# Keys and queries moved to their rows by DMA instead of by selection matrices, and the maxima of a group ended one step later

## The chip, the cores and the metric

The kernel runs on one core of a Trainium2 chip. The time is that of the device, in microseconds, of one launch; the median of several runs counts. Engines: PE (TensorE: matmuls), PEld (its weight loads), DVE (VectorE), ACT (ScalarE), POOL (GpSimd), SP (SyncE, which issues nearly all DMAs).

## What is computed

x is 2048 tokens of 128 values, all in float32, with 16 heads of 8 values. Four blocks follow each other, each added to x:

```python
x = x + causal_attention(layernorm(x), Wq, Wk, Wv, Wo)       # softmax(q k^T * 8**-0.5), lower triangle
x = x + ffn(layernorm(x))
x = x + linear_attention(layernorm(x))                       # elu(q)+1, elu(k)+1, cumulative sums of k x v
x = x + ffn(layernorm(x))                                    # the same weights again

def ffn(x):
    x = x + softmax_attention(layernorm(x) * g + b) @ Wo + bo   # no mask, 16 heads
    t = layernorm(x) * g2 + b2
    ...                                                         # the best of 8 experts, and a dense one, mixed
    return x + ff
```

## The kernel before

The softmax attention runs three times: once causal, then without a mask in each ffn. Every pass is laid out the same way. Queries are cut into four blocks of 512, heads into four quads of four heads; a **group** is one block of queries and one quad, 16 groups in all. A **step** is one tile of 128 keys of a group: PE makes four score tiles of 128 keys by 512 queries, one per head (`pe_scores`), ACT takes their exponentials (`act_exp`), PE multiplies them with the values one step later (`pe_values`). A causal group has 4, 8, 12 or 16 steps (by its block), an unmasked one 16.

The softmax needs each query's largest score first. It is found by a second calculation the other way round, queries on the partitions: a **unit** is 128 queries by up to 512 keys for one pair of heads (`pe_unit`), which DVE reduces to maxima (`dve_unit`). When the last unit of a group is reduced, DVE joins its parts (`dve_maxima`), POOL splits the negated maxima into three bf16 terms with four small operations (`pool_minus`), PE turns them onto rows (`pe_rows`), ACT copies them (`act_rows`) and SP sends them with two DMAs into three rows of the queries (`sp_rows`). The keys have ones in those rows, so the scores come out with the maximum taken off. `pe_scores` waits for both DMAs at a group's first step.

To keep float32 accuracy with bf16 matmuls, keys and queries are each split into three bf16 parts (`PA`: first, second, third), and six products of parts are wanted (`Q_PARTS`, `K_PARTS`), so a head's keys and queries take 6 x 8 = 48 rows, at half a set of partitions per head: row 0 or 64 on. They get there by **spreads**: a job is one of keys or queries, one pair of heads and one chunk of 512 tokens. `pe_spread` multiplies the three parts with selection matrices (`SEL`, which lie in W2's place and are made by POOL in `pool_selections`), three matmuls a job; `act_spread` copies the sum from PSUM to `KT` or `QT` and adds the ones (`KONE`) for keys. There are 64 jobs a pass, sent in pairs (`duos`) except for a few early ones. The score banks 4, 5 and 7 are shared in rotation by scores, spreads, row turns and context turns; `bank_free` waits for the one before.

Every engine has its own written-out order, made from `attention_schedule`: steps are counted from `begin` (negative: only maxima and spreads) to the last. Units are placed at an even rate so that a group's last one stands more than GAP steps ahead of its first step; a spread goes out in each negative step and then every second step (up to step 12 unmasked, 42 causal), and units wait for theirs. A group's turn onto rows stands two steps ahead of its first step.

SP's queue in the causal pass is: inputs (x, the weights), constants' halves, a zero fill of a DRAM buffer from QT's place, the other weights, then the 16 groups' rows. In the unmasked passes it is the rows, and W2 after the last spread (its place held the selections). In the second unmasked pass and in the preparation of linear attention the selections are made anew and W2 is loaded again.

Of the kernel before, what the change touches and what calls it, by code (L numbers as in the profile page):

```python
# [12 lines left out]
P = 128  # L13
# [23 lines left out]
GAP = 4  # L37
# [3 lines left out]
SLOT_ROW = (0, 8, 16, 24, 40, 48)  # L41
MROW = 32
# [3 lines left out]
def attention_schedule(causal):  # L46

# [31 lines left out]
    early = [[(w, pair, c) for w in range(2 if c == 0 else 1) for pair in range(2)]  # L80
             for c in range(1 if causal else CHUNKS)]
    if causal:
        rest = [(w, pair, c) for c in range(CHUNKS) for g in range(QUADS) for w in range(2) for pair in (2 * g, 2 * g + 1)]
    else:
        rest = [(0, pair, c) for g in range(QUADS) for c in range(CHUNKS) for pair in (2 * g, 2 * g + 1)]
        rest += [(1, pair, c) for c in range(CHUNKS) for pair in range(PAIRS)]
        rest = sorted(rest, key=lambda j: (j[2] if j[0] else 0, j[1] // 2))
    rest = [j for j in rest if not any(j in e for e in early)]
    duos = []
    while rest:  # L90
        one = rest.pop(0)
        two = next((j for j in rest if j[1] // 2 != one[1] // 2), rest[0])
        rest.remove(two)
        duos.append((one, two))

    def spread_step(d):
        return begin + d if d < -begin else 2 * (d + begin)

    spread = {j: spread_step(d) for d, duo in enumerate(duos) for j in duo}
    for k, (i, tt, pair, part, width, diagonal) in enumerate(units):  # L100
        b, g = groups[i]
        own = [spread.get((w, 2 * g + pair, c), begin - 1) for w, c in ((0, part), (1, b))]
        at[k] = max(at[k - 1:k] + [at[k]] + [o + 1 for o in own])
        assert at[k] < start[i] - GAP
    tail = at[-1] + 1
    sched, sent = [], 0
# [11 lines left out]
    assert sent == len(duos)  # L118
# [5 lines left out]
    return keys, groups, start, steps, units, early, duos, sched, hand, tail  # L124

def build(nc, x, a_wq, a_wk, a_wv, a_wo, l_wqkv, l_bqkv, l_wo, l_bo, ln1_g, ln1_b, f_wqkv, f_bqkv,
# [62 lines left out]
    SEL = W2S[:, 0:3 * PAIRS * P].bitcast(BF16)  # L190
    KONE = sb("KONE", 1)
# [16 lines left out]
    s_slots, s_sel, s_late = sem("slots_zeroed"), sem("selections_made"), sem("late_constants_made")  # L208
    RAW = arena(0, 4 * D)
    B1R = arena(512, P)  # L210
    MQK = arena(18432, P, BF16)
    ZERO = QT[:, :].bitcast(F32)[:, 0:SLOT_TILES * D]
    n_first, n_rest = 4 + 2, 4 + 2 + 4 + 4 + 3 + 2
    n_cst = 6
    n_sel = 1 + 12
    s_w1, s_w2 = sem("w1_loaded"), sem("w2_loaded")
    W1S = QT[:, :].bitcast(F32)[:, 0:EXPERTS * FFN]
    w2v = W2S[:, :].rearrange("p (e c d) -> p e c d", c=FC, d=D)

    def sp_inputs(sp):  # L220
# [3 lines left out]
        for i, w in enumerate((a_wq, a_wk, a_wv, a_wo)):  # L224
            sp.dma_start(RAW[:, D * i:D * i + D], w).then_inc(s_first, 16)
# [9 lines left out]
        loads = [(LW[:, 0:3 * D], l_wqkv), (LW[:, 3 * D:4 * D], l_wo), (FW[:, 0:3 * D], f_wqkv), (FW[:, 3 * D:4 * D], f_wo)]  # L235
        loads += [(LB[:, 0:3 * D], l_bqkv.partition_broadcast(P)), (LB[:, 3 * D:4 * D], l_bo.partition_broadcast(P))]
        loads += [(FBV[:, :], f_bqkv[2 * D:3 * D].rearrange("(p o) -> p o", o=1)), (FBO[:, :], f_bo.partition_broadcast(P)),
                  (FBQ[:, 0:1], f_bqkv[D:2 * D].rearrange("(p o) -> p o", o=1)),
                  (FBQ[:, 1:2], f_bqkv[0:D].rearrange("(p o) -> p o", o=1))]
# [5 lines left out]
        for dst, src in loads:  # L245
            sp.dma_start(dst, src).then_inc(s_in, 16)
# [18 lines left out]
    def pool_selections(pool, done):  # L265
        pool.memset(SEL, 0.0).then_inc(s_sel, 1)
        pool.wait_ge(s_sel, done + 1)
        sel = SEL.rearrange("p (w k j e c) -> p w k j e c", w=2, k=3, j=PAIRS, e=2)
        one = IDF[:, :].rearrange("p (j e d) -> p j e d", j=PAIRS, e=2)
        for w, parts in enumerate((K_PARTS, Q_PARTS)):  # L270
            for slot, part in enumerate(parts):
                row = SLOT_ROW[slot]
                pool.tensor_copy(sel[:, w, part, :, :, row:row + DH], one).then_inc(s_sel, 1)
# [51 lines left out]
    def prepare_linear():  # L325
# [12 lines left out]
        with nc.Block() as block:  # L338
            @block.gpsimd
            def _(pool):  # L340
                norm_pool(pool, s, 1)
                pool_selections(pool, n_sel)
# [172 lines left out]
    def attention(causal, tag=None):  # L515
        s = phase_sems("attention", ("st", "mv", "ve", "rstd", "xh", "turned", "xt", "qk", "a0", "r1", "a1", "a2k", "a2q", "vp", "vt", "u",
                                     "filled", "drained", "score", "max", "part", "minus", "rows", "pv", "kept", "rcp", "done", "masked", "bv", "bvo", "bo", "uve", "ur",
                                     *(f"g_{n}" for n in HAND), *(f"h_{n}" for n in HAND)))
        keys, groups, start, steps, units, early, duos, sched, hand, tail = attention_schedule(causal)
# [21 lines left out]
        sel_ = SEL.rearrange("p (w k j c) -> p w k j c", w=2, k=3, j=PAIRS)  # L541
# [16 lines left out]
        for c, jobs in enumerate(early):  # L558
            for j in jobs:
                place[j] = next_entry()  # L560
        for st, e in sched:
            if st == tail + 1:
                last_in[3] = -1
            for kind, i in e["jobs"]:
# [1093 lines left out]
```

## Time and profile before

| | us |
|---|---|
| median of 3 runs | 2324.13 |
| lowest and highest | 2323.51, 2328.43 |
| the profiled execution | 2321.88 |
| its span, first to last instruction | 2320.2 |
| PE busy | 2103.8 (91%) |
| DVE busy | 1812.4 (78%) |
| ACT busy | 1705.0 (73%) |
| POOL busy | 318.7 (14%) |

In the span, the causal pass takes about 0 to 503, the first unmasked one 508 to 1217, its experts to 1347, linear attention to 1456, the second unmasked pass 1460 to 2178, its experts to the end. How to read it: a matmul's end is modelled and records overlap, so a PE that is nearly always busy need not be at its peak. Idle time counts only on the engine that the others wait for. Busy time is an average over stages with different limits, so each pass is read for itself, its beginning apart from its steps.

### The profile page before, as it was taken

How to read it: one execution, taken by the hardware profiler on the slowest of the kernel's cores; microseconds unless marked ns; L12 is line 12 of the kernel's file. 1: busy time of each engine (PE TensorE's matmuls, PEld its weight loads, DVE VectorE, ACT ScalarE, POOL GpSimd, SP SyncE). 2: the span in 40 equal slices, each digit the busy share in tenths (PEclk: the TensorE clock that was granted, in tenths of full speed). 3: DMA queues.
4: the chain of work that ended last, by engine and by line, in shares of the span. 5: the costliest groups of instructions: out<-in, count | busy, mean ns of one | idle time of the engine just before them, and what ended most of it. 6: DMA issues, size and time to landing. Idle time of an engine off the chain costs nothing. (4 is left out here: it accounts for less than half of the span.)

```text
span 2320.2 us, 38099 instructions
## 1 busy us (share of the span) xinstructions
PE 2103.8 (91%) x14223; PEld 721.9 (31%) x14223; DVE 1812.4 (78%) x2237; ACT 1705.0 (73%) x3432; POOL 318.7 (14%) x579
## 2 busy tenths in 40 slices
PE   5899899979999999999997958799999999999886
PEld 3332222233222222222226834422222222222375
DVE  6667898728799999999933469588999999998233
ACT  4677788875888888888892523568888888888643
POOL 3211110124000000000003164410000000000122
PEclk9999999999999999999997979899999999999888
DMA  2000000000001000000011100000100000001011
GB/s 68 2 2 2 2 2 1 2 1 1 1 1 42 1 2 1 1 1 1 1 37 50 34 12 1 1 1 1 42 1 2 1 1 1 1 1 36 7 56 54
DMA packets 39203, 27.75 MB, mean 12 GB/s; under 512 B 5005, under 2 KB 35706, under 8 KB 39034
## 3 DMA queue, kind: packets, MB, share of 16 engines
q1 hardware_dynamic: 36986, 21.28, 3.2%
q0 software_dynamic: 2048, 4.20, 0.6%
q8 instruction: 109, 1.79, 0.3%
q14 instruction: 60, 0.49, 0.1%
HBM read 16.88 MB, written 7.86 MB: 11 GB/s over the span
## 5 line engine op out<-in xcount | busy, mean ns | idle before, releaser
L844 DVE TENSOR_REDUCE MX<-PS 128x2 f32<-128x1024 f32 (+2 forms) x1344 | 1526.0, 1181 | 152.5 <-PE PS L772 102.5
L899 ACT ACTIVATE AR<-PS 128x512 f32<-128x512 f32 (+2 forms) x2688 | 1346.9, 592 | 170.9 <-PE PS L792 169.7
L772 PE MATMUL PS<-KT,QT 64*128 64x512 bf16 (+3 forms) x2688 | 836.6, 377 | 30.8 <-DVE MX L844 25.0
L792 PE MATMUL PS<-QT,KT 64*128 64x512 bf16 (+2 forms) x2688 | 802.2, 374 | 57.5 <-ACT AR L899 13.0
L805 PE MATMUL PS<-AR,V 128*9 128x512 f32 (+3 forms) x5376 | 682.5, 579 | 5.4 <-ACT AR L899 2.7
L792 PEld LDWEIGHTS PS<-QT,KT 64*128 64x128 bf16 x2688 | 203.8, 94 | 798.7 <-ACT AR L899 632.2
L772 PEld LDWEIGHTS PS<-KT,QT 64*128 64x128 bf16 x2688 | 191.2, 93 | 257.7 <-DVE MX L844 229.5
L712 PE MATMUL PS<-AR,W2S 128*128 128x512 bf16 x576 | 140.5, 381 | 2.3 <-DVE AR L687 1.6
L805 PEld LDWEIGHTS PS<-AR,V 128*9 128x9 f32 x5376 | 80.1, 88 | 159.3 <-issue 134.6
L863 POOL CAST MP<-NM 128x16 bf16<-128x16 f32 x48 | 9.5, 197 | 769.9 <-DVE NM L851 763.1
L890 POOL TENSOR_TENSOR XH<-AR,RC 128x128 f32<-128x128 f32 x48 | 19.4, 405 | 663.0 <-PE PS L792 563.8
L725 ACT ACTIVATE KT<-PS,KONE 128x512 bf16<-128x512 f32 x96 | 61.8, 684 | 59.6 <-PE PS L712 59.5
L723 ACT CAST QT<-PS 128x512 bf16<-128x512 f32 x96 | 52.4, 587 | 47.7 <-PE PS L712 47.6
L1426 ACT ACTIVATE AR<-PS,AR 128x128 f32<-128x128 f32 x192 | 54.3, 371 | 40.7 <-PE PS L1478 40.7
L712 PEld LDWEIGHTS PS<-AR,W2S 128*128 128x128 bf16 x576 | 49.2, 98 | 82.2 <-ACT AR L899 20.4
L875 POOL TENSOR_SCALAR_AFFINE_SELECT AR<-AR 128x512 f32<-128x512 f32 x64 | 40.6, 634 | 188.6 <-ACT AR L899 188.6
L882 DVE RECIPROCAL RC<-AR 128x16 f32<-128x16 f32 x48 | 11.7, 244 | 69.8 <-ACT AR L912 69.8
L1478 PE MATMUL PS<-AR 128*128 (+1 forms) x384 | 53.4, 284 | 5.4 <-DVE AR L1363 3.5
L1595 ACT COPY AR<-PS 128x512 f32<-128x512 f32 (+1 forms) x48 | 21.4, 481 | 45.4 <-PE PS L1586 38.3
L775 PE MATMUL PS<-MQK,ID 64*128 64x128 bf16 x512 | 53.7, 216 | 0.0
L1363 DVE COPY AR<-QT 128x512 f32 x48 | 20.5, 427 | 41.0 <-PE PS L1478 39.3
L1486 PE MATMUL PS<-AR 128*128 128x128 f32 x384 | 50.1, 275 | 0.0
(202 smaller groups left out, 1429.3 us busy)
## 6 DMA issues: line engine op xcount, KB each, us to landing
W2S<-in_L_ffn_W_dram SPq DMA_DIRECT2D x16, 256.0 KB, 4.5
QT<-in_L_ffn_W_dram SPq DMA_DIRECT2D x2, 2048.0 KB, 8.1
AR<-slot_in_dram SPq DMA_DIRECT2D x12, 256.0 KB, 4.1
slot_out_dram<-AR SPq DMA_DIRECT2D x48, 64.0 KB, 1.5
slot_in_dram<-QT SPq DMA_DIRECT2D x1, 1536.0 KB, 7.5
QT<-AR SPq DMA_DIRECT2D x96, 6.0 KB
X<-in_L_attn_a_x_dram SPq DMA_DIRECT2D x4, 256.0 KB, 3.8
out_dram<-X SPq DMA_DIRECT2D x1, 1024.0 KB, 5.1
```

Source lines behind the costliest of these rows:

```text
L712: ins = pe.matmul(bank(bank_of[place[j]]), sel_[:, w, k, pair, :], PA[w][k][:, chunk(c)], start=k == 0, stop=k == 2)
L723: act.copy(dst, src).then_inc(s["drained"], 1)
L725: act.activation(dst, src, ACT.Identity, bias=KONE[:, 0:1]).then_inc(s["drained"], 1)
L772: ins = pe.matmul(dst, q, k, start=True, stop=not diagonal)
L775: ins = pe.matmul(dst[:, width - P:width], ID2[r, P * m:P * m + P], MQK2[r, P * m:P * m + P], start=False, stop=m == 1)
L792: pe.matmul(dst[:, lo:CHUNK], k, q, start=True, stop=True).then_inc(s["filled"], 1)
L805: ins = pe.matmul(ACC[32 * h:32 * h + E1, lo:CHUNK], v1_[:, kt, QUAD * g + h, :], pr[:, h, lo:CHUNK], start=kt == 0, stop=kt == keys[b] - 1)
L844: dve.tensor_reduce(mx_[:, i % 2, tt, 2 * pair:2 * pair + 2, part], src, AX.X, ALU.max).then_inc(s["max"], 1)
L899: act.activation(dst, bank(bank_of[n])[:, lo:CHUNK], ACT.Exp, scale=SCALE).then_inc(s["drained"], 1)
L1426: ins = act.activation(HTS[i][:, P * f:P * f + P], HB[i][:, P * f:P * f + P], ACT.Gelu, bias=B1C[i][:, f:f + 1])
L1478: ins = pe.matmul(HB[i][:, P * f:P * f + P], W1C[i][:, P * f:P * f + P], XTS[:, bass.ds(j * P, P)], start=True, stop=True)
L1486: ins = pe.matmul(YB[i][:, 0:D], HTS[i][:, P * f:P * f + P], W2C[i][:, P * f:P * f + P], start=f == 0, stop=f == FC - 1)
```

## The change

- The spreads go: `pe_spread`, `act_spread`, `SEL`, `pool_selections` (in the causal pass and in the preparation of linear attention) and `KONE`. The weights of q and k are loaded (or, for the ffn, copied once by POOL in `pool_by_half`) with their columns re-ordered, so that the even heads of all pairs come out on partitions 0 to 63 and the odd ones on 64 to 127, eight partitions of pairs for each of the eight values.
- In their place SP copies parts to rows: `sp_batch` issues 12 DMAs per job, each from 64 partitions of a part into 8 rows of `KT` or `QT` for all eight pairs (64 pieces of 1 KB for a chunk). The causal pass has four batches of 24 (keys and queries of a chunk), the first two ahead of group 0's rows, the third behind them, the fourth behind group 1's. An unmasked pass has a batch of 24 (chunk 0), three of 12 (keys of chunks 1 to 3), all ahead of group 0's rows, and one of 12 (queries of chunks 1 to 3) behind them.
- `sp_key_ones` writes the ones with two DMAs a pass from a row of ones (`ONER`), ahead of the batches.
- `pe_unit` waits for the batches that it reads, instead of for a drained bank. Rows used are 48 for the maxima and 51 for the scores, instead of 64.
- W2 is loaded once, in the causal pass behind group 4's rows.
- GAP is 3 instead of 4: a group's last unit stands four steps ahead of its first step instead of five, and `begin` is one step later.

```diff
-GAP = 4
+GAP = 3
...
-        while sent < min(st - begin + 1 if st < 0 else -begin + st // 2 + 1, len(duos)):
-            e["jobs"].append(("spread", sent))
-            sent += 1
...
+        sp.dma_start(FRAW, f_wqkv[:, 0:2 * D]).then_inc(s_first, 16)
...
-    def pool_selections(pool, done):
-        pool.memset(SEL, 0.0).then_inc(s_sel, 1)
...
+    def pool_by_half(pool):
+        pool.wait_ge(s_first, 16 * n_first)
+        for i in range(2):
+            pool.tensor_copy(FW[:, D * i:D * i + D].rearrange("p (e d j) -> p e d j", e=2, d=DH),
+                             FRAW[:, D * i:D * i + D].rearrange("p (j e d) -> p e d j", e=2, d=DH)).then_inc(s_fw, 1)
...
+        if causal:
+            batches = [[(w, CHUNK * c, CHUNK * c + CHUNK) for w in range(2)] for c in range(CHUNKS)]
+        else:
+            batches = [[(0, CHUNK * c, CHUNK * c + CHUNK)] for c in range(CHUNKS)]
+            batches[0].append((1, 0, CHUNK))
+            batches.append([(1, CHUNK, T)])
...
+        def sp_batch(sp, n):
+            last_chunk = max(t1 for w, t0, t1 in batches[n]) // CHUNK - 1
+            sp.wait_ge(s["a1"], 2 * last_chunk + 2)
+            sp.wait_ge(s["a2k"], last_chunk + 1)
+            sp.wait_ge(s["a2q"], last_chunk + 1)
+            for w, t0, t1 in batches[n]:
+                for m, part in enumerate((K_PARTS, Q_PARTS)[w]):
+                    for e in range(2):
+                        row = SLOT * e + DH * m
+                        sp.dma_start(KQ[w][row:row + DH, :, t0:t1], PA[w][part][SLOT * e:SLOT * e + SLOT, t0:t1]).then_inc(s[f"spread{n}"], 16)
...
+                sp_key_ones(sp)
+                ahead = 2 if causal else CHUNKS
+                for n in range(ahead):
+                    sp_batch(sp, n)
                 for i in range(n_groups):
                     sp_rows(sp, i)
-                    if not causal and i == QUADS - 1:
-                        sp.wait_ge(s["drained"], place[duos[-1][1]] + 1)
+                    if ahead + i < len(batches):
+                        sp_batch(sp, ahead + i)
+                    if causal and i == QUADS:
                         sp_second_weights(sp)
```

## Rows read from the trace of the kernel before

**Rows 1.** The page's costliest groups: line, engine, operation, count, busy, mean, idle before.
```profile
L712 PE MATMUL PS<-AR,W2S 128*128 128x512 bf16 x576 | 140.5, 381 | 2.3 <-DVE AR L687 1.6
L725 ACT ACTIVATE KT<-PS,KONE 128x512 bf16<-128x512 f32 x96 | 61.8, 684 | 59.6 <-PE PS L712 59.5
```

**Rows 2.** Busy time of each engine in three stretches, then clock and DMA.
```profile
577.00:630.00 53.00, 49.30 (x304) 12.66 (x306) 40.28 (x36) 41.66 (x82) 0.83 (x4) 1.00 0.00 1
630.00:669.00 39.00, 38.06 (x264) 8.65 (x260) 37.48 (x35) 34.18 (x67) 1.24 (x5) 1.00 0.00 1
123.00:152.00 29.00, 25.37 (x202) 8.38 (x199) 18.84 (x22) 20.32 (x45) 4.58 (x13) 1.00 0.00 1
```

**Rows 3.** Timeline (start, duration, instruction), beginning of the first unmasked pass.
```profile
516.33 1.15 POOL L692 TENSOR_TENSOR AR<-AR 128x512 bf16<-128x512 f32 x1 [7.58 <-ACT AR L682]
...
533.25 1.23 DVE L844 TENSOR_REDUCE MX<-PS 128x2 f32<-128x1024 f32 x1 [1.97 <-PE PS L772]
534.98 35.51 DVE L844 TENSOR_REDUCE MX<-PS 128x2 f32<-128x1024 f32 x31 [0.50 <-PE PS L772]
...
571.65 0.22 POOL L869 TENSOR_TENSOR MP<-NM,MP 128x16 bf16<-128x16 f32 x1
...
581.14 1.11 ACT L899 ACTIVATE AR<-PS 128x512 f32<-128x512 f32 x2
...
630.28 2.07 ACT L899 ACTIVATE AR<-PS 128x512 f32<-128x512 f32 x4 [0.31 <-PE PS L792]
```

**Rows 4.** Timeline around group 2's turn onto rows, first unmasked pass.
```profile
659.30 0.39 PE L792 MATMUL PS<-QT,KT 64*128 64x512 bf16 x1
...
661.12 0.22 POOL L869 TENSOR_TENSOR MP<-NM,MP 128x16 bf16<-128x16 f32 x1
...
661.68 0.39 PE L792 MATMUL PS<-QT,KT 64*128 64x512 bf16 x1
...
663.94 0.39 PE L815 MATMUL PS<-IDB,MP 128*12 128x128 bf16 x4
```

**Rows 5.** Timeline of SP's queue: rows of causal groups 12 and 13.
```profile
343.41 1.48 SPq L830 DMA_DIRECT2D QT<-AR  x2
...
382.22 1.48 SPq L830 DMA_DIRECT2D QT<-AR  x2
```

**Rows 6.** Timeline of SP's queue at the kernel's beginning.
```profile
5.96 2.50 SPq L232 DMA_DIRECT2D ID<-IDB  x4
...
24.29 0.26 SPq L246 DMA_DIRECT2D B2S<-in_L_ffn_rb_dram  x1
```

**Rows 7.** DMA issues: count, KB of each, median us from issue to landing.
```profile
QT<-in_L_ffn_W_dram SPq DMA_DIRECT2D x2, 2048.0 KB, 8.1
...
ID<-IDB SPq DMA_DIRECT2D x4, 16.0 KB, 1.8
```

**Rows 8.** Timeline of the causal pass: normalisation, chunk 0, groups 0, 2 and 12.
```profile
10.24 1.12 DVE L624 TENSOR_SCALAR XH<-X,MV,RSTD 128x128 f32<-128x128 f32 x4 [0.41 <-POOL RSTD L618]
...
11.45 5.21 POOL L266 MEMSET W2S<- 128x6144 bf16 x1
...
12.47 4.88 DVE L624 TENSOR_SCALAR XH<-X,MV,RSTD 128x128 f32<-128x128 f32 x4
...
28.38 1.15 POOL L692 TENSOR_TENSOR AR<-AR 128x512 bf16<-128x512 f32 x1 [2.47 <-ACT AR L682]
...
68.56 2.06 ACT L899 ACTIVATE AR<-PS 128x512 f32<-128x512 f32 x4
...
95.59 1.08 ACT L899 ACTIVATE AR<-PS 128x512 f32<-128x512 f32 x2
...
347.21 2.31 ACT L899 ACTIVATE AR<-PS 128x512 f32<-128x512 f32 x4 [0.81 <-PE PS L792]
```

**Rows 9.** Busy times of two stretches before the first unmasked pass; clock third from last.
```profile
504.00:510.00 6.00, 1.19 (x5) 1.20 (x6) 0.29 (x1) 0.00 (x0) 0.62 (x2) 0.50 0.00 1
510.00:514.00 4.00, 4.00 (x12) 2.06 (x11) 0.75 (x1) 1.53 (x3) 0.00 (x0) 0.57 0.00 0
```

More of the change, by code:

```diff
@@ L78, in attention_schedule @@
         corner = to
[L80 to L104, printed above, removed]
+    assert all(at[k] < start[u[0]] - GAP for k, u in enumerate(units))
     tail = at[-1] + 1
-    sched, sent = [], 0
+    sched = []
     for st in range(begin, len(steps) + 5):
         e = {"units": [k for k in range(len(units)) if at[k] == st], "jobs": []}
-        while sent < min(st - begin + 1 if st < 0 else -begin + st // 2 + 1, len(duos)):
-            e["jobs"].append(("spread", sent))
-            sent += 1
         for i, (b, g) in enumerate(groups):
@@ L123, in attention_schedule @@
         hand[tail + 1 + k] = op or ("", 0)
-    return keys, groups, start, steps, units, early, duos, sched, hand, tail
+    return keys, groups, start, steps, units, sched, hand, tail
 def build(nc, x, a_wq, a_wk, a_wv, a_wo, l_wqkv, l_bqkv, l_wo, l_bo, ln1_g, ln1_b, f_wqkv, f_bqkv,
@@ L515, in attention @@
     def attention(causal, tag=None):
-        s = phase_sems("attention", ("st", "mv", "ve", "rstd", "xh", "turned", "xt", "qk", "a0", "r1", "a1", "a2k", "a2q", "vp", "vt", "u",
+        s = phase_sems("attention", (*(f"spread{n}" for n in range(5)), "st", "mv", "ve", "rstd", "xh", "turned", "xt", "qk", "a0", "r1", "a1", "a2k", "a2q", "vp", "vt", "u",
                                      "filled", "drained", "score", "max", "part", "minus", "rows", "pv", "kept", "rcp", "done", "masked", "bv", "bvo", "bo", "uve", "ur",
                                      *(f"g_{n}" for n in HAND), *(f"h_{n}" for n in HAND)))
-        keys, groups, start, steps, units, early, duos, sched, hand, tail = attention_schedule(causal)
+        keys, groups, start, steps, units, sched, hand, tail = attention_schedule(causal)
         n_steps, n_groups = len(steps), len(groups)
@@ L563, in attention @@
                 last_in[3] = -1
-            for kind, i in e["jobs"]:
-                for j in duos[i] if kind == "spread" else ((kind, i),):
-                    place[j] = next_entry()
+            for job in e["jobs"]:
+                place[job] = next_entry()
             if 0 <= st < n_steps:
@@ L696, in act_values @@
             if causal:
[L697 removed]
+                act.wait_ge(s_ones, 3)
             dst = v1_[:, CT * c:CT * c + CT, :, 0:DH]
             act.copy(dst, bank(c % 2).rearrange("p (t h d) -> p t h d", h=H, d=DH)).then_inc(s["vt"], 1)
[L701 to L714 removed]
@@ L716, in act_spread @@
-        def act_spread(act, j):
-            w, pair, c = j
-            act.wait_ge(s["filled"], place[j] + 1)
-            if causal:
-                act.wait_ge(s_slots, 16)
-            dst, src = KQ[w][:, pair, chunk(c)], bank(bank_of[place[j]])
-            if w:
-                act.copy(dst, src).then_inc(s["drained"], 1)
-            else:
-                act.activation(dst, src, ACT.Identity, bias=KONE[:, 0:1]).then_inc(s["drained"], 1)
+        if causal:
[4 more added lines that the diff above has]
+            batches.append([(1, CHUNK, T)])
@@ new lines, in attention, with batch_of @@
+        n_batch = [16 * 2 * TERMS * len(jobs) + (32 if n == 0 else 0) for n, jobs in enumerate(batches)]
+        def batch_of(w, c):
+            return next(n for n, jobs in enumerate(batches) for v, t0, t1 in jobs if v == w and t0 <= CHUNK * c < t1)
+        def sp_batch(sp, n):
[8 more added lines that the diff above has]
+                        sp.dma_start(KQ[w][row:row + DH, :, t0:t1], PA[w][part][SLOT * e:SLOT * e + SLOT, t0:t1]).then_inc(s[f"spread{n}"], 16)
@@ L727, in pool_residual, with sp_key_ones @@
+        def sp_key_ones(sp):
+            for e in range(2):
+                row = SLOT * e + MROW
+                sp.dma_start(kt_[row:row + 3, :, :].rearrange("r j (c t) -> r (j c) t", t=CHUNK),
+                             ONER[:, :].unsqueeze(1).to_broadcast([3, PAIRS * CHUNKS, CHUNK])).then_inc(s["spread0"], 16)
         def pool_residual(pool):
@@ L760, in pe_unit @@
                     pe.wait_ge(s["max"], u - 1)
-                need = 1 + max(place[0, 2 * g + pair, part], place[1, 2 * g + pair, b])
-                if need > spread_seen[0]:
-                    spread_seen[0] = need
-                    pe.wait_ge(s["drained"], need)
+                for n in sorted({batch_of(0, part), batch_of(1, b)} - spread_seen):
+                    spread_seen.add(n)
+                    pe.wait_ge(s[f"spread{n}"], n_batch[n])
                 if diagonal and u < 8:
@@ L895, in act_exp @@
             act.wait_ge(s["filled"], n + 1)
+            if causal and st == 1 and h == 0:
+                act.wait_ge(s_fw, 2)
             if h == 0 and st >= RP:
@@ L939, in _ @@
                     pool_rstd(pool, c)
-                    if causal and c == 1:
-                        pool_selections(pool, 0)
                 for c in range(CHUNKS):
```

98 lines of the change are left out of this document (30 added, 68 removed).

## The prediction

> **What bounds the kernel now.** I read the page first, then the busy times by stretch, then the timelines around each attention's start. Attention fills most of the span: one causal pass, two without a mask, and each begins with a ramp in which only maxima are made. The page's costliest groups name what the change removes: 576 matmuls that spread keys and queries over selection matrices, and 192 evacuations of them on ScalarE (96 for keys are shown, 96 for queries cost about the same) [rows 1]. The stretches tell what they are worth where they stand [rows 2]. Without spreads (630 to 669) VectorE is busy 37.5 of 39 us and is the bound. While group 0's steps still carry spreads (577 to 630) it has 40.3 of 53, and in the causal pass at 123 to 152 only 18.8 of 29: there nobody is full, because a spread puts a chain PE, ScalarE, PE into one bank rotation. So a removed pair of spreads gives back more than its matmuls there, and nothing where VectorE is the bound.
>
> **Part 1: the spreads go (unmasked passes).** Group 0's first exponential is at 581.14, group 1's at 630.28 [rows 3]: 49.1 us for 16 steps. A step without spreads is 2.38 us (659.30 to 661.68) [rows 4]; the hand-off between groups adds to it. I get a clean group from two causal ones of 16 steps without spreads: their rows are sent at 343.41 and 382.22, 38.8 us apart [rows 5], of which four steps are narrower; the unmasked group is then about 39.3. Gain 49.1 - 39.3 = 9.8 us a pass.
>
> **Part 2: DMAs in their place (unmasked passes).** Batch 0 is 24 DMAs, batches 1 to 3 are 12 each, all on SyncE's queue ahead of group 0's rows; 60 in a line. None like them is in the trace. The nearest is the pair that moves a group's rows, also SBUF to SBUF and into a three-dimensional target: 1.48 us for two and the gap of 0.04 between them, so a pitch of 0.76 [rows 5]. The other SBUF copies take 2.50 for four, a pitch of 0.64 [rows 6]. I take 0.76 and keep 0.64 and, for 64 pieces instead of 6, 0.90 as an estimated upper end. Landing: 1.8 us after an issue of 0.6, so 1.2 after its end [rows 7]. The data don't limit: 2,048 KB land in 8.1 us [rows 7], so 64 KB are 0.26 us of transfer.
 No row here shows the count. The sum would be the same by it.
>
> Chunk 0's last part is ready at 516.33 + 1.15 = 517.5 [rows 3]. Batch 0: 24 x 0.76 = 18.2, so issued at 535.7, landed 536.9, first reduction about 537.3 instead of 533.25: 4 us later. All 60 are issued at 563.1 and landed at 564.3; VectorE wants the fourth part after 24 units. A unit takes (534.98 + 35.51 - 533.25) / 32 = 1.16 us [rows 3], so that is 565.2: just in time. Group 0's maxima then end at 574.6 instead of 570.5. From there: PoolE 1.4 (to 571.87) [rows 3], transposes 0.4, ScalarE's copy 0.6, two rows DMAs 1.5, landing 1.2, scores 0.6, together 5.7: first exponential 580.3 against 581.14, -0.8 us. (Before, this part took 10.6 us, since PE ran 8 units and spreads in it.) One pass: -0.8 - 9.8 = -10.6; two: -21.2. Queries 1 to 3 (12 more DMAs) go behind group 0's rows and are wanted four groups later: nothing.
>
> **Part 3: GAP 3.** The maxima of a group end one step later in the order, its turn onto rows stays two steps ahead. PoolE ends its four operations at 661.12 + 0.22 = 661.34, PE's turn starts at 663.94 [rows 4]: 2.60 us. One step later leaves 0.22. In causal groups of 16 steps a mask now stands ahead of these operations on PoolE, behind the exponentials of the same step, and the next mask behind them; there too I leave the wait at about zero. Behind PE's turn wait stand that step's scores, behind these ScalarE and, over the banks, VectorE, so a shortfall is paid in full: 48 groups x 0.3 us would be 14 us. The gain is already in part 2: six units instead of eight stand between group 0's maxima and its first step, 2 x 1.16 = 2.3 us on the bound engine.
>
> **Part 4: the causal pass.** Here the order on SyncE decides. Its loads end at 24.29 + 0.26 = 24.55 [rows 6]; one load more (0.47) and two DMAs of ones (1.5) make 26.5. Chunk 0's last part is ready at 28.38 + 1.15 = 29.5 [rows 8]. PoolE's memset of the selections, 5.21 us from 11.45, lies beside four normalisations of 4.88 us that take 1.12 otherwise [rows 8]: up to 3.8 us come back, so 25.8 to 29.5, and SyncE is free at 26.5; I start batch 0 at 27.0. Each of the four batches is 24 DMAs, 18.2 us, each pair of rows 1.5: batch 0 to 45.2, batch 1 to 63.5, group 0's rows to 65.0, batch 2 to 83.3, group 1's to 84.8, batch 3 to 103.0, group 2's to 104.5, landed 105.7. Group 0 can begin at 66.8 (68.56 before), group 1 at 86.6, group 2 at 106.3, where before it began at 95.59 [rows 8]. So the rows of groups 1 and 2 wait behind keys that nobody wants yet: +10.7 us by group 2.
> After that the spreads are missing. A clean group of 16 steps takes 38.8; 12 full steps of 2.38 leave 10.3 for the four narrow ones and the hand-off. So groups of 4, 8 and 12 steps take 10.3, 19.8 and 29.3. From group 2 to group 12: 2 x 10.3 + 4 x 19.8 + 4 x 29.3 = 217.0, so group 12 begins at 323.3 instead of 347.21 [rows 8]: -23.9.
> By the same section of the Trainium skill the two re-ordered loads of Wq and Wk (slowest dimension 2) would use two engines instead of sixteen. If chunk 0 were late by that and batch 0 began at 29.5, the causal gain would be 2.5 us smaller.
> VectorE's own work is spread by the planner at 2.2 us a step, below the step. Later groups had no spreads and stay.
>
> **Part 5: the rest.** PoolE's selections also go from the preparation of linear attention (0 to -3.8 us by the same pair of rows; other engines' work lies beside it, I take 0), the second load of W2 goes (it landed beside steps, wanted only by the experts: 0), the halves re-ordered on PoolE are two copies before step 1 (0). TensorE: while it idled at 504 to 510 the granted clock was 0.50, 1.2 of 2.4 GHz, and 0.57 in the four busy microseconds after [rows 9]. The waits for batch 0 and for the rows of groups 1 and 2 make such idle stretches: half of 4 us in each of the two causal stalls, nothing where VectorE is behind anyway: +4 (0 to 10).
>
> Sum: -21.2 - 23.9 + 4 = -41.1 us. The profiled execution has 2321.88 us, 1.7 more than its span; the median of the three runs is 2324.13. So 2280.8 for a profiled one and 2283.0 for the median.
>
> **The rivals.**
> *Cheap issue.* Issue costs 0.64 as in the plain SBUF copies. The causal chain has 102 DMAs up to group 2's rows: 102 x 0.12 = 12.2 us earlier. Batch 0 of an unmasked pass comes 2.9 us earlier and VectorE follows. -41.1 - 12.2 - 5.8 - 2 (less cold clock) = -61: 2263. For it: those copies too have 64 pieces. Against: their target is flat.
> *Slow DMAs make the kernel slower.* The price per DMA is in no row of this shape. Above 0.77 an unmasked pass is led by the queue: 60 x the excess; the causal one pays 102 x the excess. At 0.90 the kernel stands at -41.1 + 14.3 + 2 x 7.7 = -11: 2313. It becomes slower from 0.95; at 1.1 it is +34.7 + 2 x 19.7 - 41.1 = +33: 2357. Place: the queue ahead of the rows of groups 0 to 2. For it: 64 pieces into 8 partitions. Against: a copy with 64 pieces is among those at 0.63.
> *The order of the maxima costs.* PoolE's end comes 0.3 us late in all 48 groups, +14 us, with the rest as forecast: 2297. Against it stand the 0.22 us above.
> *It does nothing:* the spreads were hidden. Then 577 to 630 would look like 630 to 669; it doesn't, and I leave this 2 in 100.
>
> **How the numbers follow.** Forecast (0.70 to 0.82 us a DMA, no wait from GAP), 2270 to 2296: 0.50. Cheap issue: 0.22. Order of the maxima: 0.08. DMAs between 0.82 and 0.95, 2296 to 2322: 0.10. Slower: 0.08. Nothing: 0.02. The range goes from 2260 to 2308. A measurement of this kernel tells about 0.2%, 4.6 us, from no change. Faster by more: 0.50 + 0.22 + 0.08 + 0.08 = 0.88; the same 0.04; slower 0.08.
>
> **What would show it.** After: no matmuls on W2S in attention; batch DMAs on SyncE at a pitch of 0.76; in the causal pass group 0 at 67, group 1 at 87, group 2 at 106, then groups of 10, 20 and 29 us; unmasked, the first reduction 20 us after chunk 0's last part, 5.7 us from group 0's last maximum to its first exponential, and group 0 as long as group 1. PE's turns shouldn't wait for PoolE. Wrong it would be if VectorE waits at every part of the keys (the queue leads), if the causal groups 4 to 7 stay at 26 us, or if groups grow beyond 39.3.

## The result, and the profile after

The changed kernel takes 2314.7 us (median of 9 runs, 2301.1 to 2320.0) against 2324.1 (9 runs, 2321.0 to 2328.4) for the kernel before: a ratio of 0.9945, 95% interval 0.9931 to 0.9958 (this ratio, here and below, is estimated from all the runs; the two medians alone would give 0.9960). It is faster, by 9.4 us instead of the 41 foretold, and outside the range of 2260 to 2308. The profiled execution has 2315.43 us for a span of 2313.7; the sum had 2280.8 for it.

The spreads of [rows 1] are gone from the page's groups; in their place stand, among its DMA issues (count, KB each):

```profile
KT<-AR SPq DMA_DIRECT2D x144, 64.0 KB
QT<-AR SPq DMA_DIRECT2D x72, 64.0 KB
QT<-AR SPq DMA_DIRECT2D x24, 192.0 KB
```

First SyncE's queue in the causal pass of the changed kernel (start, duration, instruction; x12 is the number of DMAs). L689 issues keys and queries, L694 the ones, L799 a group's rows.

```profile
25.94 1.76 SPq L694 DMA_DIRECT2D KT<-ONER  x2
27.82 13.70 SPq L689 DMA_DIRECT2D KT<-AR  x12
41.56 8.09 SPq L689 DMA_DIRECT2D QT<-AR  x12
49.77 8.58 SPq L689 DMA_DIRECT2D KT<-AR  x12
...
66.55 1.60 SPq L799 DMA_DIRECT2D QT<-AR  x2
68.27 8.18 SPq L689 DMA_DIRECT2D KT<-AR  x12
76.49 8.09 SPq L689 DMA_DIRECT2D QT<-AR  x12
84.63 1.58 SPq L799 DMA_DIRECT2D QT<-AR  x2
86.32 8.18 SPq L689 DMA_DIRECT2D KT<-AR  x12
94.54 8.09 SPq L689 DMA_DIRECT2D QT<-AR  x12
103.06 17.93 SPq L799 DMA_DIRECT2D QT<-AR  x4
```

A DMA costs 8.09 / 12 = 0.67 us of issue, less than the 0.76 of [rows 5]; of those listed only the first twelve, right behind the ones, took clearly more, 1.14 each. The rows of group 1 were sent at 84.63, close to the 83.3 of the forecast. But they did not arrive; this is the timeline of PE and ScalarE at that place (in brackets the idle time before, and what ended it):

```profile
94.05 0.58 PE L761 MATMUL PS<-QT,KT 51*128 51x512 bf16 x1 [11.12 <-DMA QT<-AR]
...
94.67 2.13 ACT L870 ACTIVATE AR<-PS 128x512 f32<-128x512 f32 x4 [11.97 <-PE PS L761]
```

PE waited 11.12 us for a DMA that was issued in 1.58 from 84.63, so it landed some 8 us after its issue. What was ahead of it shows in the stretches (engines' busy times; the last three numbers are the granted clock, the share of 16 DMA engines' time, GB/s):

```profile
42.00:58.00 16.00, 4.50 (x46) 2.35 (x48) 4.33 (x7) 0.00 (x0) 0.00 (x0) 0.50 0.39 95
70.00:85.00 15.00, 11.83 (x110) 4.64 (x106) 10.60 (x14) 6.64 (x17) 3.92 (x11) 0.71 0.56 73
522.00:547.00 25.00, 5.44 (x20) 0.95 (x20) 9.26 (x9) 0.00 (x0) 20.27 (x20) 0.51 0.58 70
1495.00:1520.00 25.00, 11.02 (x38) 1.94 (x38) 19.63 (x18) 0.00 (x0) 14.40 (x14) 0.50 0.57 98
```

At 0.67 us a DMA of 64 KB the issue feeds 65.5 KB / 0.67 us = 97 GB/s. From 42 to 58 that is what moves, at a DMA share of 0.39. From 70 to 85 and from 522 to 547 only 70 to 73 GB/s move, at a higher share, 0.56 to 0.58: the transfers lag behind the issue, a backlog grows, and a small DMA behind it waits. 65.5 / 70 = 0.94 us a DMA is the true price there, not 0.67. The same kind of DMA thus had three rates in one execution: 95 GB/s at a share of 0.39, 98 at 0.57, 70 to 73 at 0.56 to 0.58.

The first unmasked pass, answering to [rows 3], on SyncE's queue, on VectorE and on ScalarE:

```profile
509.87 8.22 SPq L689 DMA_DIRECT2D KT<-AR  x12
518.13 8.09 SPq L689 DMA_DIRECT2D QT<-AR  x12
```
```profile
535.59 9.14 DVE L813 TENSOR_REDUCE MX<-PS 128x2 f32<-128x1024 f32 x8 [14.47 <-PE PS L741]
546.89 9.14 DVE L813 TENSOR_REDUCE MX<-PS 128x2 f32<-128x1024 f32 x8 [2.16 <-PE PS L741]
558.19 9.14 DVE L813 TENSOR_REDUCE MX<-PS 128x2 f32<-128x1024 f32 x8 [2.16 <-PE PS L741]
569.36 9.14 DVE L813 TENSOR_REDUCE MX<-PS 128x2 f32<-128x1024 f32 x8 [2.03 <-PE PS L741]
```
```profile
585.18 2.57 ACT L870 ACTIVATE AR<-PS 128x512 f32<-128x512 f32 x5 [3.49 <-PE PS L761]
...
625.93 2.06 ACT L870 ACTIVATE AR<-PS 128x512 f32<-128x512 f32 x4 [0.31 <-PE PS L761]
```

Batch 0 was all issued at 526.2, the first reduction began only at 535.59, and VectorE stood still for 2.1 us ahead of each further part of the keys: just what the prediction had named as the sign that the queue leads. In the second unmasked pass the same queue moved 98 GB/s and nothing of the kind shows between the reductions:

```profile
1500.37 36.28 DVE L813 TENSOR_REDUCE MX<-PS 128x2 f32<-128x1024 f32 x32 [12.39 <-PE PS L741]
```

The turn onto rows of group 2, answering to [rows 4]:

```profile
659.14 0.22 POOL L838 TENSOR_TENSOR MP<-NM,MP 128x16 bf16<-128x16 f32 x1
659.58 0.39 PE L784 MATMUL PS<-IDB,MP 128*12 128x128 bf16 x4
```

PoolE ends at 659.36, PE's first matmul of the turn starts at 659.58: the 0.22 us foretold, in the middle groups of both unmasked passes, and groups stay 39.3 us apart. It is the whole slack: the weight load ahead of that matmul starts at 659.41, 0.05 us behind PoolE's end.

### The profile page after: what moved, and what is told of

It reads as the page before. It is cut to its first block and busy times, and to the rows that moved or that the text cites. A ratio compares the mean times of both kernels' runs of the same rounds, so it can differ in the third digit from the quotient of the medians.

```text
span 2313.7 us, 36674 instructions
## 1 busy us (share of the span) xinstructions
PE 2008.8 (87%) x13647; PEld 678.7 (29%) x13647; DVE 1804.2 (78%) x2235; ACT 1601.1 (69%) x3240; POOL 303.4 (13%) x555
## 3 DMA queue, kind: packets, MB, share of 16 engines
q0 software_dynamic: 2048, 4.20, 0.6%
## 5 line engine op out<-in xcount | busy, mean ns | idle before, releaser
L741 PE MATMUL PS<-KT,QT 48*128 48x512 bf16 (+3 forms) x2688 | 857.0, 396 | 118.6 <-DVE MX L813 60.8
L761 PE MATMUL PS<-QT,KT 51*128 51x512 bf16 (+2 forms) x2688 | 805.0, 379 | 61.0 <-DMA QT<-AR 18.4
L761 PEld LDWEIGHTS PS<-QT,KT 51*128 51x128 bf16 x2688 | 204.2, 95 | 798.5 <-ACT AR L870 648.5
L741 PEld LDWEIGHTS PS<-KT,QT 48*128 48x128 bf16 x2688 | 188.6, 94 | 366.1 <-DVE MX L813 299.4
L792 ACT COPY AR<-PS 12x512 bf16<-12x512 bf16 x48 | 27.5, 574 | 157.5 <-PE PS L784 157.5
L883 ACT COPY AR<-PS 128x512 f32<-128x512 f32 x48 | 28.1, 585 | 36.6 <-PE PS L806 36.6
L1439 PEld LDWEIGHTS PS<-AR 128*128 128x128 f32 x384 | 49.5, 203 | 11.5 <-issue 8.1
L1556 ACT COPY AR<-PS 128x512 f32<-128x512 f32 (+1 forms) x48 | 21.4, 481 | 44.8 <-PE PS L1547 38.1
L1230 POOL DMA_INDIRECT AR<-slot_out_dram,AR x32 | 30.4, 951 | 138.4 <-DMA slot_out_dram<-AR 129.3
```

The costliest lines, as they stand in the source:

```text
L741: ins = pe.matmul(dst, q, k, start=True, stop=not diagonal)
L761: pe.matmul(dst[:, lo:CHUNK], k, q, start=True, stop=True).then_inc(s["filled"], 1)
L883: act.copy(CN[i % 2], bank(bank_of[n])).then_inc(s["drained"], 1)
L1230: pool.indirect_dma_start(out=YG[:, P * t:P * t + P], out_offset=None, in_=ys, in_offset=bass.IndirectOffsetOnAxis(ap=IDX[:, t:t + 1], axi ...
L1439: ins = pe.matmul(HB[i][:, P * f:P * f + P], W1C[i][:, P * f:P * f + P], XTS[:, bass.ds(j * P, P)], start=True, stop=True)
```

## The experiments

What is disputed: whether the transfers are slow because of where they write, whether the order of SyncE's queue costs the causal pass its gain, what GAP is worth, and what the ones do. Each median is beside that of the kernel before on the same chip, 2322.8 to 2325.0, and the ratios are against it; an absolute difference between two kernels that were not timed side by side carries the microsecond or two by which those medians differ.

**Rows six apart.** A DMA writes its 8 rows at a distance of 6 instead of side by side; the row of a term and element is 6e + m instead of 8m + e, for keys and queries alike, so the products are the same. Count, bytes, pieces and issue stay.

```diff
-    row = SLOT * e + DH * m
-    sp.dma_start(KQ[w][row:row + DH, :, t0:t1], ...)
+    row = SLOT * e + m
+    sp.dma_start(KQ[w][row:row + MROW:TERMS, :, t0:t1], ...)
```

> The changed kernel, only that a batch DMA writes rows 0, 6, 12 ... 42 of a half (plus the number of the term) instead of eight adjacent rows. Same number of DMAs, same pieces of 1 KB, same sources, same result. Theory A (the place written is the limit: eight adjacent rows take the pieces at 70 to 98 GB/s): pieces of 1 KB fall from 131 and 93 ns to under 70, the batches of an unmasked pass are paced by SyncE at 0.68 us, the first reduction of the first unmasked pass comes 8 us earlier and its ramp takes 36 us instead of 43, the second pass gains 4 to 5 us, the causal one 1 to 3: 2291 to 2297 against 2315. Theory B (a copy is run by too few DMA engines, wherever it writes): nothing changes, 2310 to 2318. Theory C (SyncE's issue is the limit): nothing changes either.

Measured: 2291.1 (2288.2 to 2293.5), ratio 0.9842 (0.9825 to 0.9858). Two of the same stretches, then batch 0's first DMAs and VectorE's first reductions in the first unmasked pass:

```profile
70.00:85.00 15.00, 10.98 (x104) 4.36 (x103) 9.91 (x13) 6.64 (x17) 4.21 (x12) 0.73 0.35 98
...
522.00:547.00 25.00, 12.94 (x44) 2.25 (x44) 23.11 (x21) 0.00 (x0) 15.86 (x16) 0.50 0.34 96
```
```profile
505.17 8.21 SPq L689 DMA_DIRECT2D KT<-AR  x12
...
523.89 2.36 DVE L813 TENSOR_REDUCE MX<-PS 128x2 f32<-128x1024 f32 x2 [7.46 <-PE PS L741]
```

The same bytes now move at the issue's rate at 0.34 to 0.35 of the engines' time instead of 0.56 to 0.58. Batch 0, issued from 505.17, is in use 18.7 us later (25.7 in the changed kernel; 19.8 was forecast), and VectorE is busy 23.1 of 25 us. In the causal pass group 1 began at 88.21 instead of 94.67, with its rows sent at 84.71 as before (84.63). Only the place written was changed: it is what slowed the transfers, and it cost 23.6 us.

The packets say how. From 522 to 530, in the changed kernel and then with the rows six apart:

```profile
DMA packets 607, 0.56 MB, mean 70 GB/s; under 512 B 64, under 2 KB 607, under 8 KB 607
...
DMA packets 838, 0.76 MB, mean 96 GB/s; under 512 B 92, under 2 KB 838, under 8 KB 838
```

At shares of 0.583 and 0.340 of 16 engines over 8 us, the 543 and 746 pieces of 1 KB took an estimated 0.14 and 0.06 us each (share x 16 x 8 us / pieces). So it is the single piece that is slower, not the number of engines: in both there is one small packet to about eight pieces.

**Rows two apart.** Two terms interleaved, so 8 rows lie within 15.

```diff
+    row = SLOT * e + 2 * DH * (m // 2) + m % 2
+    sp.dma_start(KQ[w][row:row + 2 * DH:2, :, t0:t1], ...)
```

> The changed kernel with the rows of one DMA 2 apart (two terms interleaved, so the 8 rows span 15) instead of side by side or 6 apart: number of DMAs, bytes, pieces and issue are the same. If the place of the rows sets the rate, and what counts is how many neighbours they share, this lies between: twice the span gives up to twice the 70 GB/s of the pass before, so the issue (96 GB/s) is the limit again and the time is 2291 to 2296. If only rows far apart (6 or more) help, it stays at 2308 to 2315. If the gain with rows 6 apart had come from elsewhere (the layout of the matmul's rows), the transfer share in the second pass stays at 0.58 at 70 GB/s here.

Measured: 2291.2 (2288.9 to 2292.4), ratio 0.985 (0.9833 to 0.9866). The stretch in the first unmasked pass:

```profile
522.00:547.00 25.00, 12.52 (x42) 2.14 (x42) 22.18 (x20) 0.00 (x0) 16.64 (x17) 0.50 0.34 96
```

Two apart is as good as six. No row shows ports, and the rule alone doesn't say why the same form moved 70 GB/s in one pass and 98 in the next. That stays open. The changed kernel's times spread over 19 us (9 runs), those with the rows six apart over 5 (4 runs).

**GAP back to 4**, in the changed kernel, then GAP 3 in the kernel before, then GAP 4 with the rows six apart.

```diff
-GAP = 3
+GAP = 4
```

> The changed kernel with GAP back at 4. If the later maxima cost nothing and save two units in each ramp, as forecast: two units of 1.16 us more ahead of the first step of each unmasked pass, less one step with units at its end: +1.5 to +2.3 us a pass, +3 to +5 in all. If the missing slack of 0.22 us costs waits, this kernel is the faster one, by up to 14 us.

Measured: 2326.7 (10 runs, 2314.9 to 2329.9), ratio 0.9991 (0.9976 to 1.0007).

> The kernel before with GAP 3 and nothing else: the spreads by matmul stay. By the forecast -3 to -7 us (one step of ramp less in each pass); by the rival that PoolE's splitting comes late, +2 to +14 us.

Measured: 2322.9 (10 runs, 2320.9 to 2328.3), ratio 0.9988 (0.9977 to 0.9999).

> The kernel with rows 6 apart alone (2291.1), with GAP back at 4. Forecast for GAP: 2.3 us in each of three passes, so 2298 here. The same step back in the changed kernel cost 12.0 us (2326.7 against 2314.7), 10.2 of it in the causal pass. If that was the order of the reductions (they are laid one step earlier and so run more unevenly), it shows here too: 2301 to 2305. If it came from the slow transfers, which met other steps, it is gone here: 2296 to 2299.

Measured: 2298.3 (2297.2 to 2301.8), ratio 0.9895 (0.9878 to 0.9913).

GAP 3 is worth 7.2 us with the rows apart (9.4 if each kernel is taken against its own kernel before), about as worked out (three passes of 2.3): the first exponential comes 2.2 us earlier in the causal pass (70.14 against 72.38). It is worth 12.0 in the changed kernel, whose times (up to 2320.0) overlap with those of its GAP 4 (from 2314.9), and 2 in the kernel before. The part beyond 7 to 9 us was seen only with the slow transfers. In the kernel before the first unmasked pass's first exponential came 4.0 us earlier but group 0 took 51.1 us and not 49.1: I read it as the maxima that no longer stand ahead of it running in its steps, which the spreads already filled. Timeline of ScalarE there, first exponentials of groups 0 and 1:

```profile
577.17 2.09 ACT L899 ACTIVATE AR<-PS 128x512 f32<-128x512 f32 x4
...
628.25 2.07 ACT L899 ACTIVATE AR<-PS 128x512 f32<-128x512 f32 x4 [0.31 <-PE PS L792]
```

**Rows first in the causal pass.** Batches 2 and 3 behind the rows of groups 3 and 4 instead of 0 and 1.

```diff
-    if ahead + i < len(batches):
-        sp_batch(sp, ahead + i)
+    late = {3: 2, 4: 3} if causal else {0: 4}
+    if i in late:
+        sp_batch(sp, late[i])
```

> The changed kernel with the third and fourth batch of the causal pass behind the rows of groups 3 and 4 instead of behind those of groups 0 and 1. If the queue of SyncE is what holds groups 1 and 2 (begin 94.7 and 113.3), group 1 begins near 82 and group 2 near 92, and the kernel gains 16 to 22 us: 2293 to 2299. If VectorE or cold PE holds them, under 5 us.

Measured: 2314.2 (2313.4 to 2318.5), ratio 0.9951 (0.9933 to 0.9968): nothing. By the expectation's words that would speak for VectorE or a cold PE, but the trace speaks for the queue. Group 3 began at 104.2 instead of 123.4; a little later the same wait stood in the timeline of SyncE and PE, twice:

```profile
118.24 1.58 SPq L799 DMA_DIRECT2D QT<-AR  x2
...
127.76 0.58 PE L761 MATMUL PS<-QT,KT 51*128 51x512 bf16 x1 [12.49 <-DMA QT<-AR]
...
136.29 14.41 SPq L226 DMA_DIRECT2D W2S<-in_L_ffn_W_dram  x8
...
151.60 1.62 SPq L799 DMA_DIRECT2D QT<-AR  x2
...
155.13 0.58 PE L761 MATMUL PS<-QT,KT 51*128 51x512 bf16 x1 [5.50 <-DMA QT<-AR]
```

The rows of group 4, ready at 111.05, were issued at 118.24 behind 24 DMAs and landed 9.5 us later behind their data. Group 4 still began 6.5 us earlier than in the changed kernel (128.4 against 134.9). That went at group 5: its rows were ready at 146.4 and stood behind the loads of the second weights, which took 14.4 us to issue right behind the backlog (5.2 in the changed kernel), and it began at 155.8 against 155.2. A batch of 16 us doesn't fit between rows that are 10 us apart at either place that was tried.

**Halves.** One half of 12 DMAs behind each of the rows of groups 1 to 4; the second weights behind rows 8 instead of rows 4.

```diff
+    if causal and 1 <= i <= 4:
+        sp_batch(sp, 2 + (i - 1) // 2, [(i - 1) % 2])
+    elif not causal and i == 0:
+        sp_batch(sp, 4)
-    if causal and i == QUADS:
+    if causal and i == 2 * QUADS:
         sp_second_weights(sp)
```

> The changed kernel, rows of 8 left side by side, but in the causal pass batches 2 and 3 are cut in halves of 12 DMAs and one half is issued behind the rows of groups 1, 2, 3 and 4 each (before: a whole batch behind rows 0 and rows 1); the loads of the second weights move behind rows 8. Placing whole batches behind rows 3 and 4 put group 3 at 104.2 us instead of 123.4, but then rows 4 waited for 24 DMAs and group 4 began at 128.4. If that queue is the cause, halves of 8.2 us of issue (11 us of transfer at 70 GB/s) fit nearly into the 10 us of a group: groups 1, 2 at 83.4 and 94 to 97, group 4 at 115 to 121 instead of 134.8, the causal pass ends 8 to 14 us earlier, the median at 2301 to 2307. If VectorE's reductions are what the causal pass waits for, the groups 1 to 4 start earlier but group 12 still starts at 337 or later, and the time stays at 2312 to 2316.

Measured: 2296.3 (2285.6 to 2301.0), ratio 0.9863 (0.9831 to 0.9896): 18.4 us less than the changed kernel, more than expected. Groups 1, 2 and 4 began at 83.7, 95.9 and 121.9, and the causal pass ended at 476.0 instead of 491.5. How much of it the weights' new place gave wasn't parted from the halves. Still the backlog holds rows up (PE waited 2.5 us for group 3's rows); with the rows six apart as well it goes.

> Both: the rows written by one DMA lie 6 apart, and the causal batches are cut in halves as in the other kernel. With the rows 6 apart a half lands within its 8.2 us of issue, below the 10 us of a group. If the two causes add up, the time is 2291.1 less 8 to 15 us: 2276 to 2283. If VectorE is the bound of the causal pass once the first groups are past, it stays at 2288 to 2292.

Measured: 2278.5 (2277.4 to 2280.7), ratio 0.9798 (0.9781 to 0.9814). The two causes nearly add up: 23.6 + 18.4 = 42.0 alone, 36.2 together. Groups 1, 2 and 4 begin at 83.1, 95.4 and 116.9.

**The ones.** Two DMAs fill the rows of ones. First they were put ahead of the loads of the halves, 19 us earlier (6.79 instead of 25.94), in the changed kernel.

```diff
         sp.dma_start(FRAW, f_wqkv[:, 0:2 * D]).then_inc(s_first, 16)
+        sp.wait_ge(s_ones, 3)
+        sp_key_ones(sp)
```

> The changed kernel with one thing moved: the two DMAs that write the rows of ones into the key tile are issued right behind the first weights (some 10 us earlier in SyncE's queue) and not ahead of batch 0. In the changed kernel the first 12 DMAs of batch 0 took 13.70 us to issue, the next 12 only 8.09. If the ones' own transfers hold the queue back, the first 12 now take 8.1 to 8.6 us, the first reduction comes 5 us earlier (48 instead of 53.0), and the median falls from 2314.7 to 2308 to 2311 (the gain in the causal pass alone). If the slow start of batch 0 has another cause (the weights' loads still landing), the pitch stays at 1.14 us and the time stays within 2 us of 2314.7. The unmasked passes stay as they are under both.

Measured: 2318.2 (10 runs, 2297.8 to 2325.0), ratio 0.9959 (0.9936 to 0.9982): not faster than the changed kernel. SyncE's queue:

```profile
6.79 1.76 SPq L695 DMA_DIRECT2D KT<-ONER  x2
8.59 7.83 SPq L208 DMA_DIRECT2D ID<-IDB  x4
...
33.31 8.52 SPq L690 DMA_DIRECT2D KT<-AR  x12
```

The twelve behind the loads are back at 0.71 us each, so the ones had held them; now they hold the four copies behind them (7.83 us, 2.50 in [rows 6]), and batch 0 begins 5.5 us later. The rival that the weights' loads held the twelve is out: here these loads stand right ahead of them. Then they were put behind batch 0, in all passes, in the kernel with rows six apart and halves; they count towards group 0's rows.

```diff
-                sp_key_ones(sp)
                 for n in range(ahead):
                     sp_batch(sp, n)
+                    if n == 0:
+                        sp_key_ones(sp)
```

> The kernel with rows 6 apart and halves (2278.5), and the two DMAs of the rows of ones issued behind batch 0 and not ahead of it (they count towards the rows of the first group, since only the exponentials' products read them). Issued ahead of other work they held it up both times: batch 0's first 12 DMAs took 13.70 us, and, put earlier, the four loads behind them 7.83 us. Chunk 0's parts are ready at 25.0 us. If the ones were the cause, batch 0 is issued from 26.0 to 42.6 and not from 27.8 to 49.7, the first reduction comes at 45 and not at 52.0, and the causal pass and the median fall by 6 to 7: 2271 to 2273. If the transfers of the second loads are what slows batch 0, its first 12 DMAs still take 12 us or more, and only the 1.8 us of the ones' issue is won: 2276 to 2278.

Measured: 2290.1 (2288.9 to 2291.8), ratio 0.9853 (0.9837 to 0.987): 11.6 slower. Batch 0 was issued from 26.01 to 42.4, the first causal reduction came at 44.8, both as expected, but the first exponential at 70.0, for rows 0, ready at 58.4, stood behind batch 1. And in the unmasked passes, where SyncE used to send the ones while it waited for chunk 0 anyway, they now slowed 36 DMAs that VectorE needs, by 5.7 us in each pass. SyncE's queue, first unmasked pass:

```profile
508.51 30.14 SPq L689 DMA_DIRECT2D KT<-AR  x36
```

Those 36 took 24.48 us with the ones ahead. **Two queues**, on top of it: ScalarE issues the last 6 DMAs of batch 0.

```diff
+                sp_batch(sp, 0, [0])
+                sp_batch(sp, 0, [1], range(0, 3))
...
+                sp_batch(act, 0, [1], range(3, TERMS))
```

> As the kernel with the ones behind batch 0, and of batch 0's 24 DMAs the last 6 (half of the queries) are issued by ScalarE, at the end of its work on the chunks, and 18 by SyncE. With the rows 6 apart the transfers took 0.34 of the queues' engines at 96 GB/s, so the issue (0.68 us each) should be what is left. Then batch 0 is there up to 6 x 0.68 = 4.1 us earlier in each pass; in the unmasked passes ScalarE has its last copy only some 5 us before SyncE would be done, so 1 to 4 us: together 6 to 11 us less than the other, 2261 to 2266. If the transfers are the limit, or VectorE's own work comes later than batch 0 anyway, it is the same within 2 us.

Measured: 2288.8 (2283.7 to 2289.9), ratio 0.9842 (0.9823 to 0.9861): 1.3 us, within the spread. In the third pass ScalarE had issued its six at 1463.8, but PE waited for batch 0 until 1472.44 (timeline of PE):

```profile
1472.44 1.04 PE L741 MATMUL PS<-KT,QT 48*128 48x512 bf16 x4 [15.57 <-DMA QT<-AR]
```

PE's start at 1472.44 is 25.1 us after the first DMA of batch 0 was issued (1447.38); with one queue it was 18.4 (1449.43 to 1467.87). So the second queue brought batch 0 later, not sooner. Meanwhile, from 1460.10, SyncE had issued the ones and keys of batch 1. I read it as the same engines serving both queues, so that the second issuer opens no second path for the data; it wasn't tried without the ones. The Trainium skill ("DMA: Bandwidth & Descriptors", section "Issuing engines are not separate DMA queues") says that DMAs of all issuing engines run on the same 16 engines and interleave, so a second issuer saves only issue time; the trace agrees as far as the second issuer gained no more than 1.3 us.

**Rows 0 ahead of batch 1's queries.** Rows six apart and halves as before; in the causal pass alone the order is: batch 0, ones, keys of batch 1, rows 0, then one half behind each of rows 0 to 4.

```diff
+                if causal:
+                    sp_batch(sp, 0)
+                    sp_key_ones(sp)
+                    sp_batch(sp, 1, [0])
...
+                    if causal and i <= 4:
+                        sp_batch(sp, 1 + (i + 1) // 2, [(i + 1) % 2])
```

> Rows 6 apart and halves (2278.5), the unmasked passes as there (ones first, while SyncE waits anyway), and in the causal pass: batch 0, the ones, the keys of batch 1, rows 0, the queries of batch 1, rows 1, then the halves of batches 2 and 3 behind rows 1 to 4. With the ones behind batch 0 in all passes the first reduction of the causal pass came 7 us earlier (44.8), but rows 0, ready at 58.4, stood behind batch 1 until 66.5 and the first exponential stayed at 70.0; and in the two unmasked passes the ones moved into the queue's busy time and cost 12 to 13 us in all. If the order of the queue is the whole cause, the first exponential now comes at 62 to 63, the unmasked ramps are back at 43.0 us, and the median is 2271 to 2274. If group 1 or the reductions of group 4 now wait for batch 1's queries instead, the causal pass ends where it did (472.5) and the time is 2277 to 2281.

Measured: 2270.8 (2269.7 to 2272.7), ratio 0.9771 (0.9754 to 0.9787). It beats both kernels, and the time is 0.2 us below what the order of the queue alone foretold (2271 to 2274). SyncE's queue, and ScalarE's first exponential at 62.63 instead of 69.9:

```profile
42.48 1.64 SPq L694 DMA_DIRECT2D KT<-ONER  x2
44.24 14.18 SPq L689 DMA_DIRECT2D KT<-AR  x12
58.46 1.58 SPq L799 DMA_DIRECT2D QT<-AR  x2
60.17 8.16 SPq L689 DMA_DIRECT2D QT<-AR  x12
70.74 1.57 SPq L799 DMA_DIRECT2D QT<-AR  x2
72.42 8.16 SPq L689 DMA_DIRECT2D KT<-AR  x12
```
```profile
62.63 0.60 ACT L870 ACTIVATE AR<-PS 128x512 f32<-128x512 f32 x1 [4.22 <-PE PS L761]
```

## Why the prediction was wrong, by its own steps

The profiled execution missed the sum by 2315.4 - 2280.8 = 34.6 us: 15.2 in the causal pass (it ended 8.7 us earlier than before, not 23.9), 15.9 in the first unmasked pass, 6.3 in the second, 1.2 at the end, less the 4 counted for the clock. Of the causal 15.2, 7.0 stood at group 2 (113.3 instead of 106.3) and 9.1 came from there to group 12; 0.9 came back after it. The measured median lies in the band of 2296 to 2322 that the rival of dearer DMAs had with a chance of 0.10.

**The step that failed: "The data don't limit".** It took a price for the data from one large load into 128 rows (2,048 KB in 8.1 us) and applied it to 64 pieces into 8 neighbouring rows. There 64 KB cost 0.94 us in the stretches at 70 GB/s, where the load's rate gives 0.26. The forecast priced only the issue, and was a little high there (0.67 to 0.72 against 0.76). Writing the same data elsewhere gave back 23.6 of the 31.7 us by which the median missed. From the start of batch 0 to the first exponential it had 62.8 us; the changed kernel took 75.3 in the first unmasked pass and 65.7 in the second; with the rows six apart 61.7 in the first. The rival of slow DMAs had the right consequence and place (the queue ahead of rows 0 to 2), but as a pitch of the issue, which in fact was 0.67 to 0.72, and 0.77 (27.67 for 36) under the backlog of the first unmasked pass. Its other use, the two re-ordered weight loads on two engines, cost nothing: chunk 0's last part was ready at 25.0, not late, and the queue was what batch 0 waited for.

**Part 4, the order in the queue.** The forecast did see that rows 1 and 2 wait behind keys that nobody wants, and with the rows six apart its timing holds: groups 0, 1 and 2 at 70.1, 88.2 and 106.2 against 66.8, 86.6 and 106.3. In the changed kernel the backlog adds to it (94.7 and 113.3). What it missed at the start is the ones: 1.14 us a DMA instead of 0.7 for the first twelve, so rows 0 were sent at 66.55 instead of 63.5. That group 2 fits to 0.1 us with the rows six apart is luck: the cheaper issue of the later batches cancels the dear start.

**Part 4, the groups from 2 to 12.** Forecast 217.0 us, measured 226.1 in the changed kernel and 224.9 even in the kernel with rows six apart and halves. The size was off, a second term that was mis-sized, by 9.1 us: the shorter groups were worked out as the group of 16 steps less its full steps, and they are longer than that. The kernel before had the answer in a row that the prediction didn't read, its groups 8 to 12, which carry no spreads: 347.2 - 226.8 = 120.4 us, 30.1 a group and not 29.3. The changed kernel took 122.6 there. So "VectorE's own work is spread at 2.2 us a step, below the step" holds only on the mean: steps of 3 us and more stand where three reductions of 1.1 us fall on one narrow step. That they are the cause is read from the traces and wasn't tried.

**Part 1 held, nearly:** group 0 took 40.7 us (585.18 to 625.93) and 39.9 in the two passes, forecast 39.3, before 49.1. The spreads were no free work.

**Part 3 held:** no wait from GAP 3 (0.22 us of slack as worked out; 0.26 in the causal groups of 16 steps), and 7 to 9 us gained where the transfers don't disturb. The rival of the order of the maxima is out.

**Part 2's ramp held:** where the transfers keep up, from first reduction to first exponential it is 43.0 us (1500.37 to 1543.34), and the forecast had 537.3 to 580.3, 43.0 too. That it fits to the tenth is luck: the reductions took 36.3 us and not 37.2, the hand-off behind them 6.7 and not 5.7.

**Part 5, the clock:** the mean granted clock fell from 0.967 to 0.920, and the waits show 0.50 in the stretches above. Causal groups 0 and 1, without the waits behind them, took 11.9 and 11.8 us, group 2 took 9.5, at a granted clock of 0.84 from 113 to 123; together about the 4 us foretold. It wasn't tried apart. The last kernel has a mean of 0.928 and is 44 us faster, so the mean does not go with the time.

## What to carry to other kernels

Price a DMA three times: its issue, its data at the rate of its own shape and place, and what queues behind it. SBUF copies into few rows want these rows spread out (two apart was enough here, for 23 us of 2315), and a small urgent copy on a shared queue wants no bulk ahead of it that takes longer than the gap to the next urgent one. A GAP or lead that is shortened pays only where the steps have room for the work that then falls into them.

## What the runs showed of the hardware

- The same DMA (64 pieces of 1 KB into 8 rows) takes 0.56 to 0.58 of the DMA engines' time at 70 to 98 GB/s with the rows side by side (0.39 at 95 in one stretch of the causal pass), 0.34 at 96 with the rows two or six apart.
- Its issue on SyncE costs 0.67 to 0.72 us where nothing holds the queue, less than that of the small copies of a group's rows (0.79 each, 1.58 for two).
- Two DMAs that write 3 rows each of a whole key tile slow whatever follows them by 5 to 6 us, at every place in the queue that was tried (the next twelve take 13.7 to 14.2 us to issue instead of 8.1 to 8.5, the next four 7.8 instead of 2.5); they were free only where the queue waited some 10 us behind them anyway.
- Six DMAs on ScalarE's queue, issued by 1463.8, were used at 1472.4 while SyncE's queue had later ones in flight; a queue of their own brought them no sooner.
